# A feed-forward first product in seven block products, laid against the end of attention in one block

## The chip, the cores and the metric

The kernel runs on one core of a Trainium2 chip. The core has five engines that run their own instruction streams side by side and meet only at semaphores: TensorE (PE, matrix products), VectorE (DVE), ScalarE (ACT), GpSimd (POOL) and SyncE (SP), which here issues DMA transfers. The working memory is SBUF with 128 partitions; TensorE writes its results to PSUM, eight banks of 128x512 floats. The metric is the device time of one execution in microseconds (us), the median of several runs.

## The reference

One transformer layer on 8 sequences of 1024 tokens with 512 channels: a normalisation modulated by a conditioning vector, an RWKV mixing stage ("attention"), a second modulated normalisation and a feed-forward stage with a gate. The list of experts covers 2048 tokens, so only the first two sequences get a feed-forward term, and all experts share w1 and w2:

```python
mod = (_silu(L0_c) @ L0_wmod).reshape(L0_c.shape[0], 6, 1, -1)
h = _layernorm(x) * (1 + ca) + sa
x = x + ga * _L0_attn_ref(h, ...)          # k, v, r projections, _wkv scan, output projection
h = _layernorm(x) * (1 + cb) + sb
x = x + gb * _L0_ffn_ref(h, ...)
# in _L0_ffn_ref
token_idx = order // TOP_K                 # order sorts 2 x 2048 expert slots
h = jax.nn.gelu(x_flat[token_idx] @ w1, approximate=True)   # 512 -> 4096
y = h @ w2                                                  # 4096 -> 512
out = zeros.at[token_idx].add(w_sorted[:, None] * y)
```

A token's two expert slots give the same y, so the kernel computes gelu(x w1) w2 once for each of the 2048 tokens and multiplies it with the sum of the two weights.

## The kernel before

**Two blocks.** `adaln_rwkv_ffn` calls `attention()` and then `ffn()`. Each opens a Block of its own, with one stream for each engine, and between the two all engines meet at a barrier. SBUF and PSUM are laid out anew in the second.

**Products in three parts.** Products that need more than the short TensorE format are split. Of each operand x ACT makes a leading part hi (a copy to the type fp32r) and DVE the rest lo = x - hi; a product is then three matmuls, hi hi, hi lo and lo hi, added up in PSUM (lines 509 to 511 in attention, 1135 to 1137 and 1153 to 1155 in the feed-forward). A matmul here takes a 128x128 stationary tile and a moving tile of 512 columns. The out-projection (L531) keeps plain fp32; one of its matmuls leaves two records in the trace.

**Attention** runs 16 steps of 512 tokens, s = 0 to 15, each in two half steps. Per step: normalisation, transposes, three mixes, the K, V and R projections, maximum and sum scans on DVE, exponentials on ACT, the output in `yT`, the out-projection, and `residual` (L778), which POOL adds to the output in memory by accumulating DMAs. The order of each stream is written out by hand in `batch()`, one step ahead. At the end of the stream of TensorE stands the second modulation (L637, and eight transposes L645, with ACT's copy L476 between them), then the last out-projection.

**Feed-forward.** The 4096 hidden columns are cut into 8 groups of 512 (FT = 4 tiles of 128), the 2048 tokens into 4 chunks of 512. A job is one group and one chunk: `first_product` makes 4 tiles of 128 hidden columns by 512 tokens, 48 matmuls; ACT reads each from PSUM through GELU (L1045) and makes its leading part (L1050); DVE makes the rest (`h_rest`, L1206); `second_product` has 48 matmuls into four banks, which DVE adds to y (`accumulate`, L1216). The first product of a job stands on TensorE ahead of the second product of the job before. Weights come as 128x4x512 tiles, one load for each group and matrix, split by ACT (L1036) and DVE (L1197).

**The stretch between.** The feed-forward begins by loading the 2048 rows it needs back from memory (L999, L1002), statistics on DVE (L1222), normalisation (L1063), 16 transposes for each chunk (L1167), modulation and leading part on ACT (L1077, L1081) and the rest on DVE (L1244). Its end is `finish` on DVE (L1276, L1281) and the stores of 16 tiles by SP (L1023).

**Where tiles lie.** Tensors are allocated one after the other. In attention `hT` holds 4 x 513 floats in a partition; `mix_hi` and `whole`/`mix_lo`, the moving operands of the projections, follow it.

## Time and profile before

| | |
|---|---|
| runs of the kernel before | 1618.69 us median of 3 (1613.35 to 1619.45) |
| profiled execution | 1617.75 us, its span 1615.9 us |
| TensorE, DVE, ACT busy | 96%, 65%, 56% of the span |
| matmul records | 6341 |
| DMA | 110.28 MB, mean 68 GB/s |
| attention, to the end of the out-projection | 0 to 872.1 us |
| feed-forward without gaps on TensorE | 932.4 to 1607.1 us |

A busy share is the time in which the engine works, as a share of the span; it is an average over stages with different limits. In a timeline each row has the start, the duration, the engine, the line of the kernel, what is written from what, and how many; in square brackets stands the idle time before it and what ended that. Matmuls are pipelined: their records overlap, so that the time from one start to the next is what one costs. PEclk is TensorE's granted clock as a share of full speed.

### The profile page before, as it was taken

Reading aid. Unit: us, or ns where it says so; the run is one execution under the profiler, and the core shown is the slowest. Engines: PE = TensorE matmul, PEld = TensorE weight load, DVE = VectorE, ACT = ScalarE, POOL = GpSimd, SP = SyncE. Lnnn points to the kernel's source line nnn. Section 1 sums busy time; section 2 is a strip of 40 time slices with the busy share of each in tenths; the row PEclk is TensorE's granted clock in tenths of the full one; section 3 lists DMA queues with packets and bytes.
Section 4 is the critical chain, followed back from the end, with each engine's and each line's share of the span. In section 5 each row is a group of like instructions: output and inputs, shape, how many; then the busy total and the mean of one; then the engine's idle time right before and its main releaser. Section 6 shows DMA issues by size and latency. Waiting matters only on the chain. (4 is left out here: it accounts for less than half of the span.)

```text
span 1615.9 us, 17612 instructions
## 1 busy us (share of the span) xinstructions
PE 1546.9 (96%) x6341; PEld 1160.4 (72%) x6341; DVE 1055.2 (65%) x1379; ACT 898.9 (56%) x1221; POOL 87.4 (5%) x80
## 2 busy tenths in 40 slices
PE   5799999999999999999995799999999999999997
PEld 3666776667776667766662688888888888888886
DVE  3899999999999999999972633232323233333345
ACT  4788888888888888888751742222223232322221
POOL 0000001010010100110101100000000000000000
PEclk9899999999999999999998899999999999999999
DMA  7113354244444333442436201010100000000112
GB/s 286 34 27 89 81 111 100 50 91 91 97 104 97 52 86 89 104 84 39 123 69 159 72 27 52 1 53 1 52 1 27 26 26 26 26 26 22 70 53 104
DMA packets 49278, 110.28 MB, mean 68 GB/s; under 512 B 4644, under 2 KB 4664, under 8 KB 48976
## 3 DMA queue, kind: packets, MB, share of 16 engines
q0 software_dynamic: 17440, 33.56, 13.8%
q1 hardware_dynamic: 31792, 76.10, 13.3%
q8 instruction: 29, 0.48, 0.1%
q14 instruction: 17, 0.14, 0.0%
HBM read 71.87 MB, written 37.78 MB: 68 GB/s over the span
## 5 line engine op out<-in xcount | busy, mean ns | idle before, releaser
L1045 ACT ACTIVATE h_raw<-up 128x512 f32<-128x512 f32 x128 | 76.5, 597 | 469.8 <-PE up L1137 469.0
L509 PE MATMUL proj<-mix_hi,wT_hi 128*128 128x512 f32 x768 | 318.9, 415 | 3.3 <-DVE mix_lo L704 3.3
L510 PE MATMUL proj<-mix_lo,wT_hi 128*128 128x512 f32 x768 | 304.7, 397 | 0.0
L511 PE MATMUL proj<-mix_hi,wT_lo 128*128 128x512 f32 x768 | 304.6, 397 | 0.0
L1206 DVE TENSOR_TENSOR h_lo<-h_raw,h_hi 128x512 fp32r<-128x512 f32 x128 | 88.4, 692 | 242.5 <-ACT h_hi L1050 242.5
L531 PE MATMUL misc<-wT,yT 128*128 128x512 f32 x512 | 226.5, 596 | 3.2 <-DVE xres L778 3.2
L1216 DVE TENSOR_TENSOR y<-down,y 128x512 f32<-128x512 f32 x128 | 88.3, 691 | 211.3 <-PE down L1155 211.3
L1135 PE MATMUL up<-xT_hi,w_hi 128*128 128x512 f32 x512 | 201.0, 393 | 5.5 <-issue 3.9
L1153 PE MATMUL down<-w_hi,h_hi 128*128 128x512 f32 x512 | 199.2, 389 | 0.9 <-ACT h_raw L1077 0.9
L1136 PE MATMUL up<-xT_lo,w_hi 128*128 128x512 f32 x512 | 200.1, 391 | 0.0
L1137 PE MATMUL up<-xT_hi,w_lo 128*128 128x512 f32 x512 | 200.0, 391 | 0.0
L1154 PE MATMUL down<-w_lo,h_hi 128*128 128x512 f32 x512 | 199.2, 389 | 0.0
L1155 PE MATMUL down<-w_hi,h_lo 128*128 128x512 f32 x512 | 199.2, 389 | 0.0
L531 PEld LDWEIGHTS misc<-wT,yT 128*128 128x128 f32 x512 | 97.6, 191 | 115.5 <-issue 112.9
L509 PEld LDWEIGHTS proj<-mix_hi,wT_hi 128*128 128x128 f32 x768 | 145.0, 189 | 44.0 <-issue 7.3
L510 PEld LDWEIGHTS proj<-mix_lo,wT_hi 128*128 128x128 f32 x768 | 145.0, 189 | 39.2 <-issue 6.6
L511 PEld LDWEIGHTS proj<-mix_hi,wT_lo 128*128 128x128 f32 x768 | 144.8, 189 | 35.5
L697 DVE SCALAR_TENSOR_TENSOR whole<-hT,one_less_mix,whole 128x512 f32<-128x512 f32 x192 | 131.2, 745 | 3.9 <-ACT whole L356 3.8
L356 ACT ACTIVATE whole<-hT,chan 128x512 f32<-128x512 f32 x192 | 122.4, 710 | 0.0
L704 DVE TENSOR_TENSOR mix_lo<-whole,mix_hi 128x1024 fp32r<-128x1024 f32 x96 | 113.0, 1219 | 8.8 <-ACT mix_hi L362 8.8
L1135 PEld LDWEIGHTS up<-xT_hi,w_hi 128*128 128x128 f32 x512 | 96.6, 189 | 27.3 <-issue 4.3
L1153 PEld LDWEIGHTS down<-w_hi,h_hi 128*128 128x128 f32 x512 | 96.1, 188 | 21.3 <-issue 1.3
(120 smaller groups left out, 2024.4 us busy)
## 6 DMA issues: line engine op xcount, KB each, us to landing
xin<-in_x SPq DMA_DIRECT2D x16, 1024.0 KB, 5.3
num<-state POOLq DMA_DIRECT2D x32, 512.0 KB, 5.1
ffn_wraw<-in_w SPq DMA_DIRECT2D x16, 1024.0 KB, 5.4
out<-xres POOLq DMA_DIRECT2D x30, 512.0 KB, 5.7
x<-out SPq DMA_DIRECT2D x4, 1024.0 KB, 6.5
out<-y SPq DMA_DIRECT2D x16, 256.0 KB, 2.0
y<-out SPq DMA_DIRECT2D x3, 1024.0 KB, 11.7
whole<-in_wmod SPq DMA_DIRECT2D x1, 2048.0 KB, 14.7
```

The costliest lines, as they stand in the source:

```text
L356: nc.scalar.activation(mix[m][:, c], hT[:, c, 1:ST + 1], ACT.Copy, scale=per["chan"][:, m, c:c + 1]).then_inc(mixprod_ready, 1)
L509: nc.tensor.matmul(proj[m][:, i], hi, mix_hi[:, m, c], start=(c == 0), stop=False)
L510: nc.tensor.matmul(proj[m][:, i], hi, mix_lo[:, m, c], start=False, stop=False)
L511: last = nc.tensor.matmul(proj[m][:, i], lo, mix_hi[:, m, c], start=False, stop=(c == CT - 1))
L531: last = nc.tensor.matmul(misc[:, t % 2], yT[:, h, c, t * P:(t + 1) * P], per["wT"][:, MO - SPLIT, c], start=(c == 0), stop=(c == CT - 1))
L697: nc.vector.scalar_tensor_tensor(out=mix[m][:, c], in0=hT[:, c, 0:ST], scalar=per["one_less_mix"][:, m, c:c + 1], in1=mix[m][:, c], op0=AL ...
L1135: nc.tensor.matmul(up[:, f], hi, xT_hi[:, c, ts], start=(c == 0), stop=False)
L1136: nc.tensor.matmul(up[:, f], hi, xT_lo[:, c, ts], start=False, stop=False)
L1137: last = nc.tensor.matmul(up[:, f], lo, xT_hi[:, c, ts], start=False, stop=(c == CT - 1))
L1153: nc.tensor.matmul(down[:, t], hi, w2_hi[:, q, f], start=(f == 0), stop=False)
L1154: nc.tensor.matmul(down[:, t], hi, w2_lo[:, q, f], start=False, stop=False)
L1155: last = nc.tensor.matmul(down[:, t], lo, w2_hi[:, q, f], start=False, stop=(f == FT - 1))
```

## The change

`attention()` and `ffn()` become one `network()` with one block and no barrier. The feed-forward's tiles are laid by hand over attention's that are no longer used (`at(...)`), and its banks are attention's (`up`, `down`).

**Seven products.** A quad is 256 hidden columns (FT = 2) by 1024 tokens (a pair of chunks), and there are 16 x 2 = 32. The 512 channels are cut into two halves, the hidden columns into two, the tokens into two, so that the first product of a quad is a 2x2 by 2x2 product of blocks. It is made of seven block products P1 to P7, each six matmuls (`product`), of sums of blocks: S1 to S4 of the weights (`w1_sums`, each group) and T1 to T3, N4 of the inputs (`x_sums`, once for each pair). The four results are put together from the seven by DVE in `hq` (u_sum, u5_sum, two p7_sums, c11, c12, c21), after ACT has taken P1. GELU works on `hq` in SBUF. The second product is as before, 8 tiles of 6 matmuls.

**The order.** In the loop a quad's P1, P6, P5, P7 stand ahead of tiles 0 to 3 of the second product of the quad before, then P2, P3, P4, then tiles 4 to 7.

**The stretch between.** The second modulation is made of 32 matmuls with 8 columns, already transposed, in step 14; chunk 0's statistics, normalisation and transposes stand in steps 14 and 15, chunk 1's after the last projection, and the last out-projection is cut in two with four of quad 0's products between. w1 comes as two transfers of 256 KB for a group, w2 as one.

**The end.** Twelve of the 16 tiles are scaled and added to the output by POOL's accumulating DMAs, the last four by DVE and SP.

```diff
-FT = 4
+FT = 2
...
+PAIRS = CHUNKS // 2
+QUADS = GROUPS * PAIRS
+TURNS = QUADS // 4
...
+        hT_at = nc.sbuf_base
+        hT = sb("hT", [P, CT, ST + 1])
+        mix_at = -(-nc.sbuf_base // 32) * 32
+        mix_hi = sb("mix_hi", [P, SPLIT, CT, ST], F32R)
+        whole_at = nc.sbuf_base
+        whole = sb("whole", [P, SPLIT, CT, ST])
+        mix_lo = nc.alloc_sbuf_tensor_at("mix_lo", [P, SPLIT, CT, ST], F32R, offset=whole_at)
+        mix = [whole[:, 0], whole[:, 1], whole[:, 2]]
+        w_at = nc.sbuf_base
...
+        B11, B21, T2, T3, B22, T1, N4 = range(7)
+        X_ORDER = (B11, B21, T2, T1, T3, B22, N4)
+        A21, A22, A11, A12, S1, S2, S3, S4 = range(8)
+        HALF = CT // 2
...
+            first = at(name + "0", [P, 5, HALF, ST], w_at + 28 * KB, dt)
+            late = at(name + "0_late", [P, 2, HALF, ST], hT_at, dt)
+            second = at(name + "1", [P, 7, HALF, ST], state_at, dt)
...
+        xq_hi = [at(f"xq_hi{p}", [P, 7, HALF, ST], (w_at, state_at + 28 * KB)[p], F32R) for p in range(PAIRS)]
...
+        w2raw = at("w2raw", [P, FT, C], whole_at + 15 * KB)
+        w2_hi = at("w2_hi", [P, FT, C], whole_at + 19 * KB, F32R)
+        w2_lo = [at("w2_lo_first", [P, C], gate_at, F32R), w2_lo_second]
...
+            sp.wait_ge(mod2_in_psum, 1)
+            load_w1(0, 0, True)
+            sp.wait_ge(in_psum[0], STEPS * 2)
+            load_y(1)
+            sp.wait_ge(in_psum[1], STEPS * 2)
+            load_y(2)
+            sp.wait_ge(in_psum[2], STEPS * 2)
+            load_y(3)
+            load_w2(0, True)
+            load_w1(1, 1, True)
...
+                    sp.wait_ge(p4_in_psum, g * 2 - 2)
+                    load_w1(g, j, False)
+                    sp.wait_ge(w2lo_ready, g * 2)
+                    load_w2(g, False)
...
+            def gelu(n, q, which, new_q0=False, new_q1=False):
+                act.wait_ge((c22_ready, c11_ready, c12_ready, c21_ready)[which], n + 1)
+                i, l = ORDER[which]
+                nc.scalar.activation(hq[q][:, i, l], hq[q][:, i, l], ACT.Gelu_apprx_tanh).then_inc(gelu_ready, 1)
+                act.wait_ge(gelu_ready, n * 4 + which + 1)
...
+            gelu(0, 0, 0, new_q0=True)
+            gelu(0, 0, 1)
+            w2_leading(0)
+            gelu(0, 0, 2)
+            gelu(0, 0, 3)
+            chunk_modulate(3, range(CT))
...
+            def product(bank, a, slot, p, q):
+                for k in range(HALF):
+                    hi, lo = w1q_hi[q][:, a - 1, k], w1q_lo[q][:, a, k]
+                    nc.tensor.matmul(up[bank], hi, xq_hi[p][:, slot, k], start=(k == 0), stop=False)
+                    nc.tensor.matmul(up[bank], hi, xq_lo[p][slot][:, k], start=False, stop=False)
+                    last = nc.tensor.matmul(up[bank], lo, xq_hi[p][:, slot, k], start=False, stop=(k == HALF - 1))
+                return last
...
+            def second_modulation():
+                pe.wait_ge(wmod2_loaded, 16)
+                pe.wait_ge(res_ready, STEPS * 4 - 9)
+                for q in range(2):
+                    for c in range(CT):
+                        for k in range(CT):
+                            last = nc.tensor.matmul(mod2_ps[:, q, c, :], wmod2[:, k, 1 - q, c * P:(c + 1) * P],
+                                                    siluT[:, k, :], start=(k == 0), stop=(k == CT - 1))
+                last.then_inc(mod2_in_psum, 1)
...
+                    elif h == 0:
+                        second_modulation()
+                        chunk_transposes(0, range(0, 1))
...
-            out_project(STEPS - 1, B - 1, 1, range(TT_), False)
+            chunk_transposes(1, range(CT))
+            out_project(STEPS - 1, B - 1, 1, range(0, 2), False)
+            first_p1(0, 0, 0, 0, False, True)
+            first_p2(0, 0, 0, True)
+            first_p6(0, 0, 0, False, True)
+            first_p5(0, 0, 0, False, True)
+            out_project(STEPS - 1, B - 1, 1, range(2, 4), False)
+            first_p7(0, 0, 0, False, True)
+            chunk_transposes(2, range(CT))
+            first_p34(0, 0, 0, True)
+            chunk_transposes(3, range(CT))
+            second_product(0, 0, 0, range(8), False)
+            first_p1(1, 1, 0, 0, True, True)
+            first_p2(1, 1, 0, True)
+            first_p6(1, 1, 0, True, True)
+            first_p5(1, 1, 0, True, True)
+            first_p7(1, 1, 0, True, True)
+            first_p34(1, 1, 0, True)
+            def turn(it, first, last):
+                for j in range(4):
+                    n, p = it * 4 + j, j % 2
+                    q, g = j // 2, it * 2 + j // 2
+                    before = n - 1
+                    gb = it * 2 + (j - 1) // 2
+                    old, new_x = not (first and j == 0), first and j < 2
+                    if new_x:
+                        continue
+                    first_p1(n, p, q, g, old, new_x)
+                    first_p6(n, p, q, old, new_x)
+                    first_p5(n, p, q, old, new_x)
+                    first_p7(n, p, q, old, new_x)
+                    second_product(before, gb, 1 - p, range(0, 4), True)
+                    first_p2(n, p, q, new_x)
+                    first_p34(n, p, q, new_x)
+                    second_product(before, gb, 1 - p, range(4, 8), True)
+            over_turns(pe, turn)
+            second_product(QUADS - 1, GROUPS - 1, 1, range(8), True)
...
+            def w1_sums(g, q):
+                for i in range(2):
+                    dve.wait_ge(w1_loaded[q], (g - q) * 16 + 32)
+                for i, (out_, a, b, op) in enumerate(((S1, A21, A22, ALU.add), (S2, S1, A11, ALU.subtract),
+                                                      (S3, A11, A21, ALU.subtract), (S4, A12, S2, ALU.subtract))):
+                    if out_ in (S2, S4):
+                        dve.wait_ge(w1_sum_ready, g * 4 + i)
+                    nc.vector.tensor_tensor(w1q[q][:, out_], w1q[q][:, a], w1q[q][:, b], op).then_inc(w1_sum_ready, 1)
...
+            def x_sums(p):
+                dve.wait_ge(xT_ready, 8 * p + 8)
+                dve.wait_ge(xlo_ready, 7 * p + X_ORDER.index(B21) + 1)
+                for i, (out_, a, b) in enumerate(((T1, T3, T1), (T2, B22, T1), (N4, N4, T2), (T3, B22, T3))):
+                    if out_ in (T2, N4):
+                        dve.wait_ge(x_sum_ready, 4 * p + i)
+                    nc.vector.tensor_tensor(xq[p][out_], xq[p][a], xq[p][b], ALU.subtract
+                                            ).then_inc(x_sum_ready, 1)
...
+            def u_sum(n, q):
+                dve.wait_ge(p1_taken, n + 1)
+                dve.wait_ge(p6_in_psum, n + 1)
+                nc.vector.tensor_tensor(hq[q][:, 1, 0], up[1], hq[q][:, 0, 0], ALU.add).then_inc(u_ready, 1)
+            def u5_sum(n, q):
+                dve.wait_ge(u_ready, n + 1)
+                dve.wait_ge(p5_in_psum, n + 1)
+                nc.vector.tensor_tensor(hq[q][:, 0, 1], up[2], hq[q][:, 1, 0], ALU.add).then_inc(u5_ready, 1)
+            def p7_sums(n, q):
+                dve.wait_ge(u5_ready, n + 1)
+                dve.wait_ge(p7_in_psum, n + 1)
+                nc.vector.tensor_tensor(hq[q][:, 1, 1], up[3], hq[q][:, 0, 1], ALU.add).then_inc(c22_ready, 1)
+                nc.vector.tensor_tensor(hq[q][:, 1, 0], up[3], hq[q][:, 1, 0], ALU.add).then_inc(u7_ready, 1)
+            def c11_sum(n, q):
+                dve.wait_ge(p2_in_psum, n + 1)
+                nc.vector.tensor_tensor(hq[q][:, 0, 0], up[0], hq[q][:, 0, 0], ALU.add).then_inc(c11_ready, 1)
+            def c12_sum(n, q):
+                dve.wait_ge(p3_in_psum, n + 1)
+                nc.vector.tensor_tensor(hq[q][:, 0, 1], up[1], hq[q][:, 0, 1], ALU.add).then_inc(c12_ready, 1)
+            def c21_sum(n, q):
+                dve.wait_ge(p4_in_psum, n + 1)
+                dve.wait_ge(u7_ready, n + 1)
+                nc.vector.tensor_tensor(hq[q][:, 1, 0], up[2], hq[q][:, 1, 0], ALU.add).then_inc(c21_ready, 1)
...
+            def last_finish(t):
+                tile = LATE + t
+                dve.wait_ge(y_in_psum, QUADS * 8 - TT_ + t + 1)
+                nc.vector.scalar_tensor_tensor(out=x1[:, t], in0=down[t], scalar=wsum[:, tile:tile + 1],
+                                               in1=f_gate[:, 1], op0=ALU.mult, op1=ALU.mult).then_inc(last_scaled, 1)
+                dve.wait_ge(last_scaled, t + 1)
+                dve.wait_ge(early_sum, TT_)
+                nc.vector.tensor_tensor(y[tile], y[tile], x1[:, t], ALU.add).then_inc(sum_ready, 1)
...
+                    u_sum(n, q)
+                    if j % 2 == 1:
+                        w2_rest(it * 2 + j // 2)
+                    u5_sum(n, q)
+                    if j % 2 == 0 and not (last and j == 2):
+                        w1_sums(it * 2 + j // 2 + 1, (j // 2 + 1) % 2)
+                    p7_sums(n, q)
+                    end = last and j == 3
+                    if end:
+                        dve.wait_ge(gates_loaded, 32)
+                        dve.wait_ge(wsum_ready, 1)
+                    for t in range(0, 4):
+                        accumulate(n - 1, 1 - q, t, old)
+                        if t == 0:
+                            h_rest(n, q, 0)
+                        if end:
+                            scale(n - 1, 1 - q, t)
+                    if j % 2 == 0 and not (last and j == 2):
+                        w1_rest(it * 2 + j // 2 + 1, (j // 2 + 1) % 2)
+                    c11_sum(n, q)
+                    c12_sum(n, q)
+                    h_rest(n, q, 1)
+                    c21_sum(n, q)
+                    h_rest(n, q, 2)
+                    for t in range(4, 8):
+                        accumulate(n - 1, 1 - q, t, old)
+                        if t == 4:
+                            h_rest(n, q, 3)
+                        if end:
+                            scale(n - 1, 1 - q, t)
             over_turns(dve, turn)
+            for t in range(TT_):
+                early_finish(t)
+                accumulate(QUADS - 1, 1, t, True)
+                scale(QUADS - 1, 1, t)
+                early_residual(t)
+            for t in range(TT_):
+                last_finish(t)
```

The first place is TensorE's stream at the end of attention. Before: the last projection, the out-projection of step 14, the second modulation, the out-projection of step 15, the branches between the blocks, and chunk 0's transposes.

```order
L511 MATMUL proj<-mix_hi,wT_lo 128x512
L531 MATMUL misc<-wT,yT 128x512 x16
L637 MATMUL proj<-xin,siluT 8x512 x8
L645 MATMUL proj<-ident,whole 128x8 x8
L531 MATMUL misc<-wT,yT 128x512 x16
L57 UNCONDITIONAL_BRANCH
L1122 UNCONDITIONAL_BRANCH
L1167 MATMUL down<-ident,y 128x128 x16
L1135 MATMUL up<-xT_hi,w_hi 128x512
L1136 MATMUL up<-xT_lo,w_hi 128x512
```

Afterwards, in the same place (proj and misc are now also the feed-forward's banks; L895 are transposes of chunk 1, L806 to L808 quad 0's P1):

```order
L930 MATMUL proj<-mix_hi,wT_lo 128x512
L951 MATMUL misc<-wT,yT 128x512 x16
L895 MATMUL proj<-ident,y_rest 128x128 x16
L951 MATMUL misc<-wT,yT 128x512 x8
L806 MATMUL proj<-xq_hi_56,w1q_hi_63 128x512
L807 MATMUL proj<-xq_lo_53,w1q_hi_63 128x512
L808 MATMUL proj<-xq_hi_56,w1q_lo_61 128x512
```

The second modulation and chunk 0's transposes have gone further up, and the out-projection is cut at eight matmuls.

The second place is DVE's stream in the feed-forward. Before: the end of the preparation and the first job of the loop.

```order
L1197 TENSOR_TENSOR w_lo<-ffn_wraw,w_hi 128x1024 x2
L1244 TENSOR_TENSOR xT_lo<-h_raw,xT_hi 128x512 x4
L1265 TENSOR_TENSOR wsum<-ew 128x16
L1206 TENSOR_TENSOR h_lo<-h_raw,h_hi 128x512 x4
L1216 TENSOR_TENSOR y<-down,y 128x512 x4
```

Afterwards, an odd quad (hq is the quad's hidden block, L1184 to L1208 the sums of products, L1137 the rest of the second weights, L1213 `h_rest`, L1225 `accumulate` of the quad before):

```order
L1184 TENSOR_TENSOR hq_70<-proj,hq_70 128x512
L1137 TENSOR_TENSOR w_lo_first<-w2raw,w_hi 128x512
L1137 TENSOR_TENSOR w_lo_second<-w2raw,w_hi 128x512
L1189 TENSOR_TENSOR hq_70<-proj,hq_70 128x512
L1194 TENSOR_TENSOR hq_70<-proj,hq_70 128x512
L1195 TENSOR_TENSOR hq_70<-proj,hq_70 128x512
L1225 TENSOR_TENSOR y_first<-proj,y_first 128x512
L1213 TENSOR_TENSOR hq_lo_72<-hq_70,hq_hi_74 128x512
L1225 TENSOR_TENSOR y_first<-proj,y_first 128x512
L1225 TENSOR_TENSOR y_first<-misc,y_first 128x512 x2
L1199 TENSOR_TENSOR hq_70<-proj,hq_70 128x512
L1203 TENSOR_TENSOR hq_70<-proj,hq_70 128x512
```

Where a job had four rests and four accumulations in two runs, a quad has seven sums, four rests and eight accumulations in one interleaved order.

## Rows read from the trace of the kernel before

**Rows 1.** The page's head and its busy shares.
```profile
span 1615.9 us, 17612 instructions
...
PE 1546.9 (96%) x6341; PEld 1160.4 (72%) x6341; DVE 1055.2 (65%) x1379; ACT 898.9 (56%) x1221; POOL 87.4 (5%) x80
```

**Rows 2.** Busy time by stretches: window, length, engines, PEclk, DMA, GB/s.
```profile
110.00:840.00 730.00, 725.65 (x2818) 509.02 (x2816) 709.80 (x871) 605.67 (x776) 69.57 (x57) 1.00 0.40 86
872.00:932.00 60.00, 34.65 (x161) 27.59 (x160) 33.60 (x68) 37.55 (x60) 8.13 (x5) 0.80 0.38 117
932.00:1607.00 675.00, 674.58 (x2976) 558.48 (x2976) 222.10 (x306) 179.74 (x278) 0.00 (x0) 1.00 0.10 33
```

**Rows 3.** TensorE's timeline at the hand-over: start us, us, engine, line.
```profile
857.56 0.63 PE L645 MATMUL proj<-ident,whole 8*128 8x8 f32 x8 [0.77 <-ACT whole L476]
858.12 14.00 PE L531 MATMUL misc<-wT,yT 128*128 128x512 f32 x32
888.75 3.57 PE L1167 MATMUL down<-ident,y 128*128 128x128 f32 x16 [16.63 <-ACT y L1063]
...
914.53 0.77 PE L1135 MATMUL up<-xT_hi,w_hi 128*128 128x512 f32 x1 [3.95 <-issue]
...
918.51 0.63 PE L1135 MATMUL up<-xT_hi,w_hi 128*128 128x512 f32 x1
...
932.42 0.47 PE L1153 MATMUL down<-w_hi,h_hi 128*128 128x512 f32 x1 [0.93 <-ACT h_raw L1077]
```

**Rows 4.** Timeline of all engines at the end.
```profile
1606.84 0.39 PE L1155 MATMUL down<-w_hi,h_lo 128*128 128x512 f32 x1
...
1612.82 0.69 DVE L1281 TENSOR_TENSOR y<-y,x 128x512 f32<-128x512 f32 x1
```

**Rows 5.** TensorE's timeline inside attention, four places.
```profile
741.31 0.39 PE L510 MATMUL proj<-mix_lo,wT_hi 128*128 128x512 f32 x1
...
746.44 0.39 PE L511 MATMUL proj<-mix_hi,wT_lo 128*128 128x512 f32 x1
...
759.14 1.04 PE L489 MATMUL misc<-ident,xin 128*128 128x128 f32 x8
...
828.66 0.40 PE L511 MATMUL proj<-mix_hi,wT_lo 128*128 128x512 f32 x1
...
830.76 0.40 PE L511 MATMUL proj<-mix_hi,wT_lo 128*128 128x512 f32 x1
```

**Rows 6.** Groups by line and shape: busy us, mean ns, idle before.
```profile
L704 DVE TENSOR_TENSOR mix_lo<-whole,mix_hi 128x1024 fp32r<-128x1024 f32 x96 | 113.0, 1219 | 8.8 <-ACT mix_hi L362 8.8
...
L1206 DVE TENSOR_TENSOR h_lo<-h_raw,h_hi 128x512 fp32r<-128x512 f32 x128 | 88.4, 692 | 242.5 <-ACT h_hi L1050 242.5
L1216 DVE TENSOR_TENSOR y<-down,y 128x512 f32<-128x512 f32 x128 | 88.3, 691 | 211.3 <-PE down L1155 211.3
...
L1045 ACT ACTIVATE h_raw<-up 128x512 f32<-128x512 f32 x128 | 76.5, 597 | 469.8 <-PE up L1137 469.0 <-DVE xT_lo L1244 0.8
...
L1276 DVE SCALAR_TENSOR_TENSOR y<-y,wsum,ffn_wraw 128x512 f32<-128x512 f32 x16 | 11.9, 744 | 0.0
...
L664 DVE BATCH_NORM_AGGREGATE mv<-bn 128x2 f32<-128x6 f32 x64 | 5.7, 152 | 0.0
```

**Rows 7.** The page's DMA issues: count, KB each, us to landing.
```profile
ffn_wraw<-in_w SPq DMA_DIRECT2D x16, 1024.0 KB, 5.4
...
out<-y SPq DMA_DIRECT2D x16, 256.0 KB, 2.0
y<-out SPq DMA_DIRECT2D x3, 1024.0 KB, 11.7
```

**Rows 8.** DVE's timeline in the last half steps of attention.
```profile
832.04 2.46 DVE L735 TENSOR_TENSOR_SCAN state<-state_bufs,state 128x512 f32<-128x512 f32 x2 [3.39 <-ACT state_bufs L388]
...
841.56 1.22 DVE L759 SCALAR_TENSOR_TENSOR out_weight<-kp_er,out_weight 128x1024 f32<-128x1024 f32 x1
...
850.48 1.22 DVE L768 TENSOR_TENSOR yT<-num,out_weight 128x1024 f32<-128x1024 f32 x1
```

More of the change, by code:

```diff
@@ L47, with network @@
 SCALE1, SHIFT1, SCALE2, SHIFT2 = range(4)
-def attention(nc, io, per, scratch, out):
+def network(nc, io, per, scratch, out):
     with ExitStack() as ctx:
@@ L450, in batch @@
                         mixprods(s + 1, 0, range(CT), True)
+                    if last and h == 1:
+                        chunk_modulate(0, range(0, 2))
                     evacuate_r(u, behind)
@@ L1317, in adaln_rwkv_ffn @@
         }
[L1318 to L1322 removed]
+        network(nc, io, per, scratch, out)
 _INS = {
```

822 lines of the change are left out of this document (465 added, 357 removed).

## The prediction

> **What bounds the kernel now.** I read the page's busy shares first, then the busy time of each engine by stretches, then TensorE's own timeline where one stage hands over to the other, then the rows of the engines that TensorE waits for there.
>
> TensorE is busy 96% of the span, DVE 65%, ACT 56% [rows 1]. In the feed-forward stretch TensorE has 674.58 of 675 us, DVE a third, ACT a quarter [rows 2]: nothing is waited for there, only the number of matmuls and the time from one to the next count. From the first dense one at 932.42 [rows 3] to the last at 1606.84 [rows 4] there are 2976 [rows 2], so they start 674.42/2975 = 0.2267 us apart. In attention TensorE has 725.65 of 730 us and DVE 709.80 [rows 2]: two full engines, and matmuls 5.13/22 = 0.2332 us apart [rows 5].
>
> Between the stages TensorE is not full: 34.65 of 60 us, with a mean granted clock of 0.80 [rows 2]. Its timeline shows the last out-projection ending at 872.1, then 16.63 idle before the first feed-forward transposes at 888.75, 3.95 more before 914.53, and dense work only from 932.42 [rows 3]. Counted back from the end, 3072 feed-forward matmuls at 0.2267 would have begun at 1607.07 - 696.4 = 910.6; so 38.5 us are lost after 872.1.
>
> **The change part by part.** The profiled execution took 1617.75 us (span 1615.9 and 1.85 outside it), 0.94 below the median of 1618.69 and inside the runs' spread; I work against 1617.75 and add no correction.
>
> *Matmuls.* A quad (256 hidden columns by 1024 tokens) takes 7 x 6 = 42 matmuls for the first product where 48 did, and 48 for the second as before. 32 quads x 6 = 192 fewer, at 0.2267 [rows 3, 4]: **-43.5 us**. The Trainium skill ("TensorE: Matmul & The Clock Gate", Back-to-back issue gap) gives an isolated gap of N/2.4 + 2.5 ns, 215.8 ns for 512 columns, and by that the term would be 41.4; the rows show more, and they decide.
>
> *What the saving costs elsewhere.* DVE has per two quads 2 x 19 operations of 128x512 (7 sums that read PSUM, 4 rests, 8 accumulations) at 0.691 as the accumulation and the rest have it [rows 6] = 26.3; four weight sums of 128x256, not in the trace, between the 0.152 of a tiny operation and 0.691 [rows 6], 0.6 to 2.8 in all, I take 1.7; weight rests of 0.95 and 1.22 (the second by the 1219 ns row, the first between it and 691) and 2 x 0.69. That is 31.5 us beside 180 matmuls or 40.8 us, 77%. ACT has two takes of P1, eight GELUs, eight copies and the weights' leading parts, about 14 us at the 0.597 of a 128x512 one [rows 6]. Both are hidden unless a single wait binds. The quad puts four tiles of the old second product (24 matmuls, 5.44 us) between P7 and P2, so that DVE's sums of P1, P6 and P5 are done when P2, P3 and P4 want their banks. The tightest wait I find is the rest of the second weights in each odd quad: it stands on DVE behind u_sum, is ready some 5.0 us into the quad and is wanted after P7, 24 matmuls or 5.44 us in. I cost it at nothing; without that cover it is about 1 us in 15 quads. Weight loads become two of 256 KB where one of 1024 KB landed in 5.4 us [rows 7]; they have the best part of a group's 41 us, so nothing.
>
> *Spacing.* Why 0.2332 in attention [rows 5] and 0.2267 in the feed-forward [rows 3, 4], with one shape and type? It is not DVE's traffic: DVE idles 3.39 us up to 832.04 [rows 8], and from 828.66 to 830.76 the nine intervals are still 0.2333 each [rows 5]. What remains is where the moving operand begins. In bytes from the allocations, hT (4 x 513 x 4 = 8208) pushes mix_hi and mix_lo to 32 off a multiple of 64, while every feed-forward operand of before begins on one. A row of 2048 bytes then touches 33 pieces of 64 bytes and not 32; the spacings stand as 35 to 34 (1.029), just one piece more. After the change the feed-forward's tiles are laid over attention's: xq_hi0, five of seven slots of xq_lo0, w2_hi and w2_lo_second, all moving operands, lie behind hT and are 32 off; those of token pair 1 and w2_lo_first are not. Per two quads that is 28 + 10 of 84 first-product matmuls and 40 + 40 of the 96 others, 118 of 180; over 32 quads 1888, x 0.0065 = **+12.3 us**. Bounds: 0, or all 2880 of them, 18.7. The Trainium skill ("SBUF — State Buffer", Who interferes with whom) gives TensorE read ports that no other engine uses, which agrees that traffic is not the cause; no page ties a start address to speed.
>
> *The hand-over.* Second modulation (32 matmuls with 8 columns, two records each) and chunk 0's transposes now stand in steps 14 and 15. 64 records cost 0.079 each by the 8x8 transposes (8 in 0.63) [rows 3] = 5.0, or by the 128x128 ones (8 in 1.04) [rows 5] 0.13 = 8.3; 8 columns are nearer the first, 5.5. Three groups of four transposes at 0.52 [rows 5] are 1.6. So step 14's last projection, after which the out-projection stood at 831.0 (830.76 [rows 5]), ends 7.1 later, at 838.1. In the last half step DVE's full denominator moves from 841.56 [rows 8] to about 848, and the last yT, now behind chunk 1's statistics, from 851.7 (850.48 + 1.22 [rows 8]) to about 856.4. After chunk 1's transposes half of the last out-projection runs 858.6 to 865.6 (16 of its 32 records in 14.00 [rows 3]), then P1, P2, P6, P5 with small waits to 871.9, the other half to 878.9, P7, chunk 2's transposes with ACT between them, P3 and P4 to 885.7. Chunk 3's transposes and the first second product wait for ACT, which stands in four GELUs and in chunk 3's modulation: 7 idle and 2 more at the lower level of the clock (1.2 GHz), as from 914.53 to 918.51, where records take 0.63 after the 3.95 idle [rows 3]. Second product from 896.4, with its accumulations 3.9 late behind pair 1's sums on DVE, to 910.3; quad 1's seven products, 9.5, and 3.3 of waits for pair 1's operands: at 923.1 48 + 42 + 42 = 132 matmuls are done. Before, 132 of dense work from 910.6 would be done at 940.6. **-17.5 us**. Bounds: 0 (each chunk still passes one ACT, and the gaps merely move) to -27 (no idle before 896, full clock).
>
> *Tail.* Before, the last matmul starts at 1606.84, DVE's last sum at 1612.82 [rows 4], and the span ends at 1615.9, 8.8 after the last matmul's 0.2267. Afterwards 12 tiles are stored early by accumulating DMAs, whose landing no row shows; the last four need two operations each (0.744 and 0.691 [rows 6]) and a store of 2.0 [rows 7]. I put 10.2, **+1.4**; bounds 0 and +5 (a landing like the 11.7 of the longest load [rows 7] sets the end).
>
> Sum: 1617.75 - 43.5 + 12.3 - 17.5 + 1.4 = **1570.4 us**.
>
> **The rivals.**
> A. The spacing stays 0.2267: 1570.4 - 12.3 = 1558. For it: it never moved in the feed-forward stretch. Against it: there every operand began on a multiple of 64, and the 35 to 34.
> B. Faster, but less. Either the hand-over gains nothing, 1570.4 + 17.5 = 1588, since every chunk's preparation still passes ACT, which now has GELUs between; or DVE's waits show, 1 us in each of 30 quads, 1600. For it: one order on DVE with seven waits for PSUM in a quad, at more than twice the former load. Against it: 9 idle us on DVE per two quads.
> C. Not faster: DVE sets the loop. The place is the row of sums from P1 to P4, the price is per operation. To lose 47 us in 15 pairs of quads, a pair must take 41.6 + 3.1 = 44.7 us, so 38 operations (44.7 - 5.2)/38 = 1.04 us each; beyond that it is slower, at 1.1 us 1570.4 + 15 x 5.4 = 1651. Against it: the accumulation already reads PSUM and SBUF and writes SBUF at 0.691 [rows 6].
> D. Seven products, but no time saved: the banks of P2 and of P3 are free only after DVE or ACT has read them. Two waits as long as a take of P1, 0.597 [rows 6], in each quad would cost 32 x 1.19 = 38.2 of the 43.5, and the time would be 1608. Against it: the four tiles between P7 and P2. I count it with B.
>
> **How the numbers follow.** Forecast 0.52, A 0.25, B and D 0.18, C 0.05. The forecast's own range, with the hand-over and the tail at half their bounds, is 1558 to 1585. The range of 8 in 10 takes in A with a better hand-over and most of B: **1549 to 1597**. About 0.5%, 8 us, is what a measurement of this kernel can tell from no change. Faster by more than that means under 1610.6: the forecast, A and nearly all of B, 0.93; within it, the edge between B and C, 0.03; slower, the rest of C, 0.04.
>
> **What would show it.** In the loop TensorE should be busy near 100%, and the start-to-start time should have two sizes within one quad: 0.233 where w2_hi or pair 0's operands move, 0.227 in pair 1's first products; one size throughout means A. DVE should be near 77% there. Idle time of TensorE before P2, P3 or a tile of the second product, put down to u_sum, the weights' rest or an accumulation, means B or C. Step 14's last projection should end near 838, and the seventh product of quad 1 near 923. The forecast is wrong if two quads of the loop take less than 41.2 or more than 42.0 us, or if the 132nd matmul ends after 935.

## The result and the profile after

The changed kernel takes 1587.64 us (median of 4 runs, 1587.09 to 1591.12), the kernel before 1617.18 beside it: a ratio of 0.9828 [0.9807, 0.9848]. It is faster by 29.5 us; 47.3 had been forecast. The time lies inside the range, 17 us above the number and 2.6 above the upper end of the forecast's own range.

The page's head after, against [rows 1]:

```profile
span 1585.3 us, 18642 instructions
...
PE 1511.7 (95%) x6189; PEld 1131.0 (71%) x6189; DVE 1320.8 (83%) x1821; ACT 940.0 (59%) x1285; POOL 87.5 (6%) x82
```

DVE has gone from 65% to 83%. Whether that matters is read by stretches, against [rows 2] (window, length, PE, PEld, DVE, ACT, POOL, PEclk, DMA share, GB/s):

```profile
110.00:800.00 690.00, 678.69 (x2675) 482.55 (x2674) 676.53 (x845) 582.56 (x751) 65.90 (x54) 1.00 0.40 91
860.00:930.00 70.00, 57.55 (x221) 39.37 (x219) 60.57 (x88) 38.67 (x55) 4.80 (x5) 0.93 0.20 35
930.00:1560.00 630.00, 629.23 (x2708) 508.30 (x2707) 445.97 (x694) 207.48 (x329) 2.44 (x2) 1.00 0.09 27
1560.00:1585.30 25.30, 8.47 (x32) 5.33 (x30) 16.61 (x25) 0.00 (x0) 4.87 (x4) 0.79 0.66 124
```

In the loop TensorE still has 629.23 of 630 us: DVE's doubled work there (71%) makes it wait once, 0.77 us for the last quad's hidden block. Between the stages TensorE is fuller than before, and the last 25 us are new: a third of them TensorE, the rest DVE, POOL and transfers.

TensorE's timeline at the hand-over, against [rows 3] (start, duration, engine, line, what, idle before and releaser):

```profile
807.91 8.65 PE L984 MATMUL misc<-siluT,xin 128*128 128x8 f32 x64
...
841.69 0.40 PE L930 MATMUL proj<-mix_hi,wT_lo 128*128 128x512 f32 x1
841.93 7.03 PE L951 MATMUL misc<-wT,yT 128*128 128x512 f32 x16
851.48 7.10 PE L951 MATMUL misc<-wT,yT 128*128 128x512 f32 x16 [2.52 <-DVE xres L1382]
...
889.55 1.03 PE L895 MATMUL proj<-ident,y_rest 128*128 128x128 f32 x8
897.66 1.97 PE L895 MATMUL proj<-ident,y_rest 128*128 128x128 f32 x8 [7.07 <-ACT xq L525]
900.69 0.76 PE L873 MATMUL proj<-w_hi,hq_hi 128*128 128x512 f32 x1 [1.07 <-ACT xq L525]
901.25 0.63 PE L874 MATMUL proj<-w_lo_first,hq_hi 128*128 128x512 f32 x1
...
926.24 0.47 PE L806 MATMUL proj<-xq_hi,w1q_hi 128*128 128x512 f32 x1 [0.93 <-DVE xq_lo L1178]
...
927.71 0.39 PE L806 MATMUL proj<-xq_hi,w1q_hi 128*128 128x512 f32 x1
```

The row at 927.71 is the 133rd feed-forward matmul, so 132 are done then; the forecast had them done at 923.1 and called itself wrong beyond 935. The 7.07 idle before 897.66 and the records of 0.63 us behind it, at the clock's lower level (1.2 GHz), stand as foretold; the stretch's mean granted clock is 0.93 where it was 0.80. What is late is the start: the second modulation took 8.65 us, and the clock fell in it (below, with the hand-over's runs).

The end, from the timeline of all engines, against [rows 4]:

```profile
1562.05 0.50 PE L873 MATMUL proj<-w_hi,hq_hi 128*128 128x512 f32 x1 [0.24 <-DVE y_rest L1225]
...
1564.70 0.51 PE L873 MATMUL proj<-w_hi,hq_hi 128*128 128x512 f32 x1 [0.99 <-DVE y_rest L1225]
...
1571.28 0.39 PE L875 MATMUL misc<-w_hi,hq_lo 128*128 128x512 f32 x1
...
1571.96 1.21 POOL L493 DMA_DIRECT2D out<-y_rest  x1 [4.50 <-issue]
...
1576.19 0.69 DVE L1254 TENSOR_TENSOR y_rest<-y_rest,x 128x512 f32<-128x512 f32 x1
...
1579.19 1.22 POOL L493 DMA_DIRECT2D out<-y_rest  x1 [6.02 <-issue]
```

The last four tiles wait for their banks, 0.24 and then 0.99 each; DVE is done at 1576.9; and POOL issues its last accumulating transfer at 1579.19, 6.1 before the end.

Last the loop's pace. Two places in TensorE's timeline, one in attention, one in the loop (pair 1's first product, whose moving operands begin on multiples of 64 bytes):

```profile
828.03 0.39 PE L928 MATMUL proj<-mix_hi,wT_hi 128*128 128x512 f32 x1
...
829.84 0.39 PE L930 MATMUL proj<-mix_hi,wT_lo 128*128 128x512 f32 x1
...
1210.66 0.40 PE L806 MATMUL proj<-xq_hi,w1q_hi 128*128 128x512 f32 x1
...
1214.88 0.39 PE L873 MATMUL proj<-w_hi,hq_hi 128*128 128x512 f32 x1
```

Attention: 8 intervals in 1.81 us, 0.2263 each, although mix_hi still lies 32 off a multiple of 64 (in [rows 5] it was 0.2333). The loop: 18 intervals in 4.22, 0.2344. Both go against the forecast's rule. Over the 2699 intervals from 927.71 to 1554.80, in which TensorE waits for nobody, the mean is 0.2323, where before had 0.2267.

**Where the 30.6 us between the two spans came from**, each by the way the forecast counted it:

| | forecast | measured | from |
|---|---|---|---|
| 192 matmuls fewer, at 0.2267 | -43.5 | -43.5 | count; the run with eight products bears it out |
| spacing, 2748 matmuls after the 132nd | +12.3 | +15.6 | 2748 x (0.23235 - 0.22667) |
| hand-over, to the 132nd matmul | -17.5 | -12.9 | 927.7 against 940.6 |
| waits in the last 48 matmuls | 0 | +5.2 | 643.8 from 927.7 to 1571.5, less 2748 x 0.23235 |
| last matmul to the end | +1.4 | +5.0 | 13.8 against 8.8 |
| sum | -47.3 | -30.6 | |

### The profile page after: what moved, and what is told of

It reads as the page before. It is cut to its first block, busy times and chain, and to the rows that moved or that the text cites. A ratio compares the mean times of both kernels' runs of the same rounds, so it can differ in the third digit from the quotient of the medians.

```text
span 1585.3 us, 18642 instructions
## 1 busy us (share of the span) xinstructions
PE 1511.7 (95%) x6189; PEld 1131.0 (71%) x6189; DVE 1320.8 (83%) x1821; ACT 940.0 (59%) x1285; POOL 87.5 (6%) x82
## 4 chain that ended last, share of the span: by engine, by line
PE 44%; DVE 29%; ACT 14%; issue 11%; DMA 2%; DVEq 1%; SPq 0%; POOL 0%; ACTq 0%; POOLq 0%
PE proj L806 6%; PE proj L808 6%; PE proj L807 6%; DVE state L1328 5%; DVE whole L1301 5%; PE misc L875 3%; PE proj L873 3%; PE proj L875 3%; PE misc L873 3%; PE proj L874 3%; PE misc L874 3%; ACT whole L624 2%; ACT state_bufs L651 2%; DVE kp_er L1332 2%; DVE out_weight L1363 2%
## 5 line engine op out<-in xcount | busy, mean ns | idle before, releaser
L806 PE MATMUL proj<-xq_hi,w1q_hi 128*128 128x512 f32 x448 | 177.7, 397 | 3.2 <-DVE xq_lo L1178 1.6
L808 PE MATMUL proj<-xq_hi,w1q_lo 128*128 128x512 f32 x448 | 176.9, 395 | 0.0
L807 PE MATMUL proj<-xq_lo,w1q_hi 128*128 128x512 f32 x384 | 151.6, 395 | 0.0
L630 ACT ACTIVATE mix_hi<-whole 128x1024 fp32r<-128x1024 f32 x96 | 97.7, 1049 | 18.0 <-DVE whole L1301 18.0
L873 PE MATMUL proj<-w_hi,hq_hi 128*128 128x512 f32 x256 | 102.5, 400 | 3.2 <-DVE y_rest L1225 1.2
L873 PE MATMUL misc<-w_hi,hq_hi 128*128 128x512 f32 x256 | 101.5, 396 | 2.0 <-DVE y_rest L1225 2.0
L1213 DVE TENSOR_TENSOR hq_lo<-hq,hq_hi 128x512 fp32r<-128x512 f32 x128 | 88.2, 689 | 17.7 <-ACT hq_hi L578 17.6
L806 PEld LDWEIGHTS proj<-xq_hi,w1q_hi 128*128 128x128 f32 x448 | 84.1, 188 | 25.4 <-issue 3.2
L875 PE MATMUL proj<-w_hi,hq_lo 128*128 128x512 f32 x256 | 101.9, 398 | 0.0
L875 PE MATMUL misc<-w_hi,hq_lo 128*128 128x512 f32 x256 | 101.6, 397 | 0.0
```

The lines of the kernel that those rows point to most:

```text
L806: nc.tensor.matmul(up[bank], hi, xq_hi[p][:, slot, k], start=(k == 0), stop=False)
L807: nc.tensor.matmul(up[bank], hi, xq_lo[p][slot][:, k], start=False, stop=False)
L808: last = nc.tensor.matmul(up[bank], lo, xq_hi[p][:, slot, k], start=False, stop=(k == HALF - 1))
L873: nc.tensor.matmul(down[t % 4], hi, w2_hi[:, f], start=(f == 0), stop=False)
L875: last = nc.tensor.matmul(down[t % 4], lo, w2_hi[:, f], start=False, stop=(f == FT - 1))
```

## The experiments

Each was timed against the kernel before on one chip. The changed kernel's own 1587.64 belongs to other runs of the kernel before (1617.18), so with it a run is compared by its ratio or, in us, to about 2.

**What sets the time from one matmul to the next.** The first run times the matmul alone, with both operands shifted by 32 bytes at a time.

```diff
+def group(mos, sos, n=REP):          # byte offsets of the moving and the stationary tile
+    ...
+    last = nc.tensor.matmul(banks[:, b], st[:, so + 128 * k:so + 128 * k + 128],
+                            mv[:, mo + 512 * k:mo + 512 * k + 512], start=(i == 0), stop=(i == n - 1))
+for mo in (0, 32, 64, 288):
+    for so in range(0, 1024, 32):
+        group((mo,), (so,))
```

> No part of the reference is computed: TensorE alone issues groups of matmuls of one shape (128x128 by 128x512, fp32r) in which only the byte offsets of the moving tile (0, 32, 64, 288) and of the stationary tile (0 to 992 in steps of 32) change, then four groups of 40 beside continuous work of DVE and ACT on 128x512 tiles. Theory 1, the place of the operands decides: groups of one offset pair have one spacing, 0.227 us where moving and stationary tile begin at the same place modulo 512 (or 64), about 0.233 elsewhere, and the groups beside DVE and ACT have the same spacing as the quiet ones. Theory 2, the work of the other engines decides: all quiet groups 0.227, those beside DVE and ACT 0.233. Theory 3, only the moving tile's own offset from a multiple of 64 decides: 0.227 for moving offsets 0 and 64, 0.233 for 32 and 288, whatever the stationary tile's.

The busy times of six groups; each window reaches from a group's first matmul to the next group's (12 matmuls in the first four, 40 in the others; x counts one more that still runs). Offsets moving/stationary: 0/0, 0/32, 32/0, 32/32, then beside DVE and ACT at work 0/0 and 0/288 (moving 288):

```profile
22.95:25.68 2.73, 2.73 (x13) 2.25 (x12) 0.00 (x0) 0.00 (x0) 0.00 (x0) 1.00 0.00 0
25.68:28.48 2.79, 2.79 (x13) 2.25 (x12) 0.00 (x0) 0.00 (x0) 0.00 (x0) 1.00 0.00 0
112.00:114.80 2.80, 2.80 (x13) 2.25 (x12) 0.00 (x0) 0.00 (x0) 0.00 (x0) 1.00 0.00 0
114.80:117.56 2.76, 2.76 (x13) 2.25 (x12) 0.00 (x0) 0.00 (x0) 0.00 (x0) 1.00 0.00 0
457.11:466.19 9.07, 9.07 (x41) 7.51 (x40) 8.87 (x15) 8.87 (x18) 0.00 (x0) 1.00 0.00 0
466.19:475.51 9.32, 9.32 (x41) 7.51 (x40) 9.32 (x17) 9.32 (x19) 0.00 (x0) 1.00 0.01 2
```

Where the offsets are alike a group is short, where they differ by 32 it is long, whichever of the two is shifted. The fourth row, 32/32, is short only in its second half: its first seven intervals are uneven and slow (231 ns in the mean), then it has 227. None of the other 15 groups with like offsets begins so. Within the groups, once the pace is steady, all 128 pairs fall on one curve of the difference (stationary less moving) modulo 256 bytes: 0 gives 226.7 ns, 192 about 229, 128 about 232, and 32, 64, 96, 160 and 224 give 233 to 234. DVE and ACT change nothing here: 9.07/40 = 0.2268 and 9.32/40 = 0.2330 beside them. The Trainium skill ("SBUF — State Buffer", Who interferes with whom) lets TensorE share no read port with them, which this agrees with. The Trainium skill's formula for the isolated gap of two matmuls ("TensorE: Matmul & The Clock Gate", Back-to-back issue gap) gives 215.8 ns for 512 columns; no place here meets it, and the measured 226.7 decides.

Does the real kernel follow the curve? The changed kernel does, product by product. Its allocations put pair 1's inputs at 128 modulo 256, pair 0's at 224 (but for two late slots), and the first weights at 192 in even groups and 224 in odd ones. Pair 1's first products, 64 and 96 apart, stand at 0.2333 and 0.2344. Pair 0's with odd groups are alike, and they are the loop's fastest, 23 intervals of 0.2297 here, nine of them 0.227:

```profile
1178.64 0.39 PE L806 MATMUL proj<-xq_hi,w1q_hi 128*128 128x512 f32 x1
...
1183.92 0.40 PE L808 MATMUL proj<-xq_hi,w1q_lo 128*128 128x512 f32 x1
```

Then runs that move the tiles. First the kernel before, with 32 bytes set in front of its weights, so that only the first product's stationary tiles move against the others:

```diff
+        shifted = sb("shifted", [P, 8])
```

> The kernel before with 32 unused bytes ahead of its first weights, so that in the first product the stationary tiles begin 32 bytes off the moving ones (which stay on a multiple of 64), and in the second product both tiles begin 32 off a multiple of 64, at the same place modulo 512. Theory 1, the relation of both tiles: first product 0.233 instead of 0.2267 (1536 x 0.0066 = 10 us more, 1627), second unchanged. Theory 3, the moving tile alone: first product unchanged, second 0.233, also about 10 us more. Theory 2, the other engines' work: nothing changes, 1617.

Measured 1.0068 [1.005, 1.0085]. TensorE's timeline of one job, second product and then first:

```profile
1199.73 0.39 PE L1156 MATMUL down<-w_hi,h_lo 128*128 128x512 f32 x1
...
1203.81 0.39 PE L1156 MATMUL down<-w_hi,h_lo 128*128 128x512 f32 x1
...
1206.84 0.40 PE L1136 MATMUL up<-xT_hi,w_hi 128*128 128x512 f32 x1
...
1215.00 0.40 PE L1138 MATMUL up<-xT_hi,w_lo 128*128 128x512 f32 x1
```

18 intervals of 0.2267 in the second product, 35 of 0.2331 in the first: a slow loop can be made in the kernel before by one pad. Then the changed kernel with its tiles shifted, once so that the two operands of each product are alike, once so that all operands of both products have one remainder:

```diff
-            second = at(name + "1", [P, 7, HALF, ST], state_at, dt)
+            second = at(name + "1", [P, 7, HALF, ST], state_at + 64, dt)
...
-        w2_hi = at("w2_hi", [P, FT, C], whole_at + 19 * KB, F32R)
+        w2_hi = at("w2_hi", [P, FT, C], whole_at + 19 * KB + 192, F32R)
```

> The changed kernel with its tiles moved by 32 to 480 bytes, so that every operand of the feed-forward's matmuls begins on a multiple of 64 and moving and stationary tile of one product begin at the same place modulo 512; no instruction added, dropped or reordered. In the changed kernel the loop's matmuls stood 0.2327 us apart over 2724. Theory 1 (place of the operands): 0.2267 in the loop, 2724 x 0.0060 = 16 us less, about 1571. Theory 2 (the other engines' work): same spacing, within 2 us of 1587.

```diff
+        sb("step", [P, 48])
         hT_at = nc.sbuf_base
...
-            w1_at = (xin_at, whole_at)
+            w1_at = (xin_at + 192, whole_at)
```

> The changed kernel with every matmul operand of the feed-forward (and of attention's projections) on one place modulo 256; the aligned version had them alike within one product, but at 192 in the first product and at 128 in the second, and its loop stood at 0.2286 over 2700 matmuls. Theory (after a change of place a few matmuls are slow until the new one is taken up): 0.2267 throughout, 5 us less than the aligned version, 0.973 of the kernel before. Rival (what is left over 0.2267 comes from DVE's and ACT's work): as the aligned version, 0.976.

Measured 0.9761 [0.9745, 0.9778] and 0.9748 [0.9731, 0.9764], spans 1573.5 and 1570.7. The same window of the loop in the changed kernel, and in the last of these:

```profile
930.00:1545.00 615.00, 615.00 (x2648) 497.10 (x2647) 432.11 (x672) 203.79 (x323) 0.00 (x0) 1.00 0.08 26
```

```profile
930.00:1545.00 615.00, 613.87 (x2708) 508.12 (x2707) 446.22 (x694) 207.07 (x328) 2.44 (x2) 1.00 0.09 28
```

2708 matmuls where 2648 were. Over the same 2699 intervals as above, ahead of TensorE's first wait at the end, they stand 0.2267 apart, as in the kernel before. With the operands alike only within each product it is 0.2278: each stretch of a first product there begins with ten slow intervals and each of a second product with three, after which both have 0.227. So the spacing cost 2699 x (0.2323 - 0.2267) = 15 us in the loop, and no computation had to be changed to have them back. The time gained is 13 us by the ratios (0.9828 to 0.9748). Neither run met its number: the first stayed 5 us short of its 1571, and the second came out 2 us below the first and not 5, which had been counted from a mean (0.2286) that holds the waits of the end.

**Are seven products worth what eight cost?** P4 is issued twice in each quad.

```diff
                 product(2, A22, N4, p, q)
+                product(2, A22, N4, p, q)
```

> The changed kernel with P4 issued twice in each quad (the second time over the first), so 48 matmuls instead of 42 for the first product; DVE and ACT do the same work. If TensorE sets the pace of the loop: 192 x 0.2327 = 44.7 us more, 1632. If DVE's chain or its waits set it (rival B or C): less than 25 us more. Its time against the kernel before is the hand-over, the tail and the spacing without the saved matmuls: about +15.

Measured 1.008 [1.0063, 1.0097], 1628.34 us, 40.7 us more than the changed kernel. From quad 2's first product to the last quad's second, 180 of the 192 added matmuls cost 41.9 us, 0.2326 each (669.0 us for 627.1). The 12 in the first two quads cost 1.8, as they lie partly in waits, and the end is some 3 us shorter. With eight products the change would be slower than before: the matmuls saved and the hand-over pay for the new spacing and the tail, and what is left is the gain. That they save nothing (the forecast's D) is refuted.

**Is DVE near the bound?** Four more operations of 128x512 stand in each quad on DVE.

```diff
+                    for i in range(4):
+                        dve.wait_ge(more, n * 4 - 7 + i)
+                        nc.vector.bn_stats(f_bn6[:, i], xq_lo[1][B22][:, 0]).then_inc(more, 1)
```

> The changed kernel with four more operations of DVE in each quad of the loop (statistics of a 128x512 tile, results unused), placed between the first four accumulations and the sum with P2; each about 0.6 us, so DVE goes from some 76% to 88% of a quad. If TensorE sets the pace and DVE's waits have slack (the prediction's reading): within 3 us of 1587. If DVE's chain of sums sets it (rival C): 30 x 2.4 = 72 us more.

Measured 0.9819 [0.9802, 0.9835] where the changed kernel has 0.9828. The loop's window:

```profile
930.00:1545.00 615.00, 615.00 (x2648) 497.09 (x2648) 500.89 (x791) 204.03 (x326) 0.00 (x0) 1.00 0.08 25
```

DVE went from 432 to 501 of 615 us, 81%, and the same 2648 matmuls stand in the window. Rival C has no ground here.

**The hand-over.** First, eight of the second modulation's 32 matmuls are left, so that its length is seen to move what comes behind:

```diff
-                        for k in range(CT):
-                            last = nc.tensor.matmul(mod2_ps[:, q, c, :], wmod2[:, k, 1 - q, c * P:(c + 1) * P], ...
+                        last = nc.tensor.matmul(mod2_ps[:, q, c, :], wmod2[:, 0, 1 - q, c * P:(c + 1) * P], ...
```

> The changed kernel with 8 of the 32 matmuls of the second modulation (only the first 128 of its 512 inputs; the feed-forward's values are others, its work is the same). They took 8.65 us in step 14 where the prediction had 5.5. If they stand on the path to the end: some 6.5 us less, 1581. If DVE, which is full there, sets the pace of the last steps anyway: within 2 us of 1587.

```profile
807.23 1.85 PE L983 MATMUL misc<-siluT,xin 128*128 128x8 f32 x16
...
832.46 0.40 PE L930 MATMUL proj<-mix_hi,wT_lo 128*128 128x512 f32 x1
```

Measured 0.9753 [0.9737, 0.9769]. Step 14's last projection is 9.2 earlier, the loop 8.5, the last matmul 8.55, the span 11.0. I had expected 6.5, TensorE's records alone (8.65 - 1.85 = 6.8). The main thing missing is the clock. Windows over the modulation and the projections behind it, the first two in the changed kernel, the third in this run:

```profile
807.91:813.40 5.49, 5.49 (x51) 5.49 (x50) 4.99 (x6) 5.46 (x7) 0.69 (x1) 1.00 0.79 143
813.40:820.23 6.83, 6.83 (x27) 6.22 (x27) 3.72 (x6) 1.93 (x2) 0.00 (x0) 0.50 0.26 77
```

```profile
807.23:832.69 25.46, 25.46 (x129) 21.37 (x128) 21.28 (x26) 17.96 (x22) 1.90 (x2) 1.00 0.58 155
```

In the changed kernel the granted clock is 0.50, its lower level (1.2 GHz), from 813.40 to 820.23; TensorE had gone from dense work to these small matmuls without a pause. From there a record of the modulation starts 0.213 after the one before, where it was 0.112, and the projections stand 0.43 apart. With 16 records the clock stays at 1.00. From the end of the modulation to the last projection TensorE is 1.75 us faster for it; 6.8 by the records and 0.7 of an earlier start make up the 9.2. DVE waits 3.0 us for the modulation's result in the changed kernel and no longer here, but TensorE has no idle time from 807.91 to 841.69, so that wait is no part of the 9.2. At the end POOL's six transfers took 28.2 us from first to last issue instead of 30.7, which is the rest of the 11.0.

Second, ACT makes chunk 3's modulation ahead of quad 0's GELUs, as the 7.07 idle us before 897.66 were put down to it:

```diff
+            chunk_modulate(3, range(CT))
             gelu(0, 0, 0, new_q0=True)
...
-            chunk_modulate(3, range(CT))
```

> The changed kernel with chunk 3's modulation ahead of quad 0's four GELUs on ACT instead of behind them. In the changed kernel TensorE stands 7.07 us between the two halves of chunk 3's transposes, and ACT works from 889.8 to 900.3 without a pause on the GELUs, their copies, the second weights and this modulation. If the order is what costs: up to 7 us less, 1581. If the sum of ACT's work is what costs, since the second product waits for the last of it in any order: within 2 us of 1587, and the wait moves behind the transposes.

```profile
888.59 1.03 PE L895 MATMUL proj<-ident,y_rest 128*128 128x128 f32 x8
890.06 1.33 PE L895 MATMUL proj<-ident,y_rest 128*128 128x128 f32 x8 [0.43 <-ACT xq L525]
900.30 0.80 PE L873 MATMUL proj<-w_hi,hq_hi 128*128 128x512 f32 x1 [8.92 <-DVE hq_lo L1213]
```

Measured 0.983 [0.9812, 0.9847]: no change. The wait has only moved, from the transposes to the second product, which needs the GELUs that now come later. Either way ACT has the same work before 900; 1.28 us of it (at 889.76 in the changed kernel) is a table load ahead of the first GELU, which the forecast did not count.

**The end.** DVE does the four accumulations and scalings ahead of its other work, so that TensorE's banks come free at once:

```diff
             for t in range(TT_):
-                early_finish(t)
                 accumulate(QUADS - 1, 1, t, True)
                 scale(QUADS - 1, 1, t)
+            for t in range(TT_):
+                early_finish(t)
                 early_residual(t)
```

> The changed kernel with DVE's last operations in another order: the last quad's four accumulations and scalings first, then the early scalings and residuals of the last four tiles; the same instructions and the same six accumulating DMAs of POOL. In the changed kernel TensorE waits 4.3 us in all for these accumulations in its last 24 matmuls. If that sets the end: 4 us less, 1583. If POOL's row of six transfers, 5.9 us from one to the next since 1548.5, sets it: at most 1 us less.

All engines' timeline:

```profile
1568.79 0.40 PE L875 MATMUL misc<-w_hi,hq_lo 128*128 128x512 f32 x1
...
1574.72 1.21 POOL L493 DMA_DIRECT2D out<-y_rest  x1 [4.41 <-issue]
...
1580.66 1.22 POOL L493 DMA_DIRECT2D out<-y_rest  x1 [4.73 <-issue]
```

TensorE ends 2.5 earlier, yet the time is 1588.22, 0.9829 [0.9813, 0.9846]: the same. POOL's last issue is no earlier (1580.66), since six transfers 5.6 to 7.5 apart need some 30 us from the first. The traces show why they stand so far apart: a transfer lands 5.3 to 7.2 us after its issue, and the next is issued 0.27 to 0.36 us behind that landing, though the program has no wait for it; in the changed kernel the gaps are the same 0.27 to 0.36. The last lands at 1586.08, 0.6 before the end of the span. The end hangs on that row, not on TensorE.

**What follows from all of it.** One remainder for all operands, and at the end five transfers on POOL instead of six (the other six tiles go by SP, their residual added by DVE):

```diff
-LATE = TOKT - TT_
+LATE = 10
...
+            for t in range(8):
+                accumulate(n, 1, t, True)
+                if t == 3:
+                    residual_sum(2)
+                scale(n, 1, t)
+                if t >= 3:
+                    residual_sum(t)
```

> Operands as in the version with one place, and a shorter tail: POOL adds 10 tiles instead of 12 (five transfers), the other six get their residual on DVE and are stored by SP; 20 operations of DVE after the last quad instead of 24. If the spacing and POOL's row each cost what they seem to: 16 us less by the spacing, 5 by the tail, 1567 or 0.969 of the kernel before. If the tail's end is set by DVE and not POOL: 3 instead of 5.

```profile
span 1565.5 us, 18643 instructions
```

```profile
1552.31 0.39 PE L877 MATMUL misc<-w_hi,hq_lo 128*128 128x512 f32 x1
...
1557.76 0.75 DVE L1233 SCALAR_TENSOR_TENSOR y_rest<-y_rest,wsum,w2raw 128x512 f32<-128x512 f32 x1
...
1558.77 1.21 POOL L495 DMA_DIRECT2D out<-y_rest  x1 [4.72 <-DVE y_rest L1233]
...
1560.66 0.69 DVE L1241 TENSOR_TENSOR y_rest<-y_rest,x 128x512 f32<-128x512 f32 x1
```

1567.39 us (1566.13 to 1567.8), 0.9701 [0.9685, 0.9717]: faster than both kernels, and 7 us faster than the place alone. POOL's last issue stands 0.26 behind the scaling that it waits for (1557.76 + 0.75), and 0.27 behind the landing of the transfer before it (1558.50): the row and DVE now end together. The last landing of the kernel is SP's last store, 1565.12, with POOL's at 1564.50. The run changes DVE's order too; that order alone gained nothing with six transfers.

## Why the prediction was right in direction and 17 us off

*Matmuls.* Right: 192 fewer at 0.2267 are 43.5; the run with eight products gives 40.7 back.

*DVE and ACT beside them.* Right to cost them at nothing. The tightest wait named, the rest of the second weights, does not show: from 932 to 1560 TensorE has one wait, 0.77 us, for the last quad's hidden block. DVE is at 71%, not 77%: it was counted by records of 0.69 that overlap, and back to back they start some 0.6 apart (1550.51 and 1551.11). Two quads take 41.8 us (1178.64 to 1220.44), inside the 41.2 to 42.0 foretold.

*Spacing.* This step failed. Its premise, "What remains is where the moving operand begins", with a row that "touches 33 pieces of 64 bytes and not 32", is wrong: what counts is where the moving operand begins against the stationary one, modulo 256 bytes. The two sets of rows it was built on fit both readings, since in the attention of before the two operands are 32 apart modulo 256 and in its feed-forward they are alike. A third place would have told them apart; the chip told it in one run. The price of a bad place was right (0.2333 against 0.2267), but it was laid on the wrong matmuls: 1888 at 0.2333 and the rest at 0.2267 were foretold, and every product of the loop stands between 0.2297 and 0.2344. That +15.6 came for +12.3, under the stated bound of 18.7, is luck. The foretold sign, 0.227 in pair 1's first products, showed 0.2333 and 0.2344; the fastest are pair 0's with odd groups.

*Hand-over.* Right in mechanism but for the clock in step 14, 4.6 short in size. The mis-sized term is the 64 records of the second modulation: 0.135 each, 8.65 in all, above the 5.5 taken ("8 columns are nearer the first") and just above the upper bound of 8.3. They cost 0.112 each at the full clock; the rest is the clock's fall at 813.40, 1.4 us in them and 1.75 more in the projections behind, where the forecast had a fall only behind the 7 idle us. The next event, step 14's last projection, was to end at 838.1 and ended at 841.9. From there the walk of waits holds to about 1 us: first second product at 900.7 for 896.4, 132 matmuls done at 927.7 for 923.1. As ACT's order makes no difference, the 7 idle us are ACT's amount of work; the forecast had named that cause for its bound of 0 ("each chunk still passes one ACT").

*Tail.* This failed too: +1.4 was forecast, with +5 as the upper bound; 5.0 came after the last matmul, and 5.2 more as waits of TensorE: for the hidden block, then for banks behind DVE's `early_finish` and `early_residual` (0.99 ahead of each of three tiles). The 10.2 belong together, for without the bank waits the time is the same. The forecast had looked at how long one accumulating transfer takes to land; what counts is that six stand in a row on POOL, each issued only once the one before has landed, some 6 us from issue to issue.

*The rivals.* A (1558) is out: the spacing did change. B's 1588 is the measured time, but not by its mechanism: the hand-over gained 12.9 us and DVE made the loop wait for 0.8 us in all. A number that hits is no evidence for its story. C and D are refuted by the runs with four more operations and with eight products.

## What to carry to other kernels

When tiles are laid anew over old ones, read the matmul's start-to-start time before and after, in each product by itself; a change of a few ns that repeats at the same place points at addresses, and one map of offsets on the chip is cheaper than a rule read off two places. Small matmuls are not free: 64 records with 8 columns cost as much as 38 full ones at 0.2267, and the clock fell to its lower level in them, which the dense matmuls behind paid too. Check the granted clock of such a stretch before a late event is put down to a wait. At the end of a kernel look at which queue has the longest row of transfers, for freeing an engine ahead of it gained nothing here.

## What the hardware showed that was not expected

- The spacing of matmuls of type fp32r, 128x128 by 128x512, is, at a steady pace and in steps of 32 bytes, a function of (stationary start - moving start) modulo 256 bytes, from 226.7 to about 234 ns; the absolute start makes no difference there, nor does work of DVE and ACT. A move to other starts can be followed by slow intervals even between like offsets, three to ten where they were seen. Why it is so no run here shows.
- In attention the tiles moved into a good relation by the same change (0.2333 to 0.2263), and no time came of it: DVE has 676.53 of 690 us there, and the out-projection that began at 796.12 before begins at 795.49.
- The granted clock fell to 0.50 (813.40 to 820.23) while TensorE worked without idle time on 64 records with 8 columns, and stayed at 1.00 where it had 16 of them.
- Six accumulating transfers of 512 KB stand 5.5 to 8.1 us apart on POOL though the program lets none wait for another: each is issued 0.27 to 0.36 us after the one before has landed (once 1.85, where the program waits for DVE). From first to last issue six took 28.2 to 31.5 us.
